# VectorE builds every one-hot row of the edge count, and ScalarE evicts the counts as two-byte tiles

### Which function is being tuned?

```python
def rgcn_conv(h, src, dst, edge_type, w_rel, w_root, bias):
    xw = jnp.einsum('nd,rde->rne', h, w_rel)            # 3 relations
    msg = xw[edge_type, src]
    onehot = jax.nn.one_hot(edge_type, NUM_REL, dtype=h.dtype)
    count = jax.ops.segment_sum(onehot, dst, num_segments=num_nodes)
    inv = jnp.where(count > 0, 1.0 / jnp.maximum(count, 1.0), 0.0)
    msg = msg * inv[dst, edge_type][:, None]
    agg = jax.ops.segment_sum(msg, dst, num_segments=num_nodes)
    return agg + h @ w_root + bias
...
    h = jnp.maximum(_layernorm(x, axis=-1), 0.0)        # 1250 nodes x 768
    h = jnp.concatenate([h, node_emb[node_type]], axis=-1)   # x 896
    for each of three layers: h = relu(rgcn_conv(h, ...))    # 896, 768, 768 out
    return x + h
```

### What was edited?

The keys are kept in f16. VectorE makes all four rows of a group, two main and two source; GpSimd has no part left. ScalarE makes no rows: it copies each counted PSUM bank to one of four f16 tiles in SBUF (`win_tmp`), and VectorE adds that tile to `counts`. The counting matmul waits for the eviction of the bank instead of the addition. ScalarE's round comes ahead of the weight split between the blocks, where it stood behind it before. The three column chunks of the gathering change from 417, 417, 416 to 416, 416, 418.

```diff
@@ -47,8 +47,8 @@
 BLOCKS = sum(T)
-CHUNKS = ((0, 417), (417, 417), (834, 416))
-CHUNK = 417
+CHUNKS = ((0, 416), (416, 416), (832, 418))
+CHUNK = 418
 BANK = 512
 H0_CHUNKS = tuple((c, min(BANK, N - c)) for c in range(0, N, BANK))
@@ -67,8 +67,7 @@
 LAST_WIN = N_PAD - WIN
 RING = 4
-ACT_SLOTS = (3,)
+TMP = 4
 FAR_STEPS = 7
 DVE_NORMS = 7
@@ -119,8 +118,7 @@
 STORE_CREDIT = 64
 RESID_CREDIT = 32
 DONE_CREDIT = 1
-SRC_CREDIT = 1
-SRC_B_CREDIT = 1
+TMP_CREDIT = TMP
@@ -267,19 +265,18 @@
         ring_src = flat_ih[:, RING * SUBS * WIN_COLS:RING * SUBS * (WIN_COLS + P)].rearrange(
             "p (s u c) -> p s u c", s=RING, u=SUBS)
         used = RING * SUBS * (WIN_COLS + P) // 2
-        keys_t = flat_i[0:SUB, used:used + 4 * SUBS * GROUPS].rearrange("p (a u g) -> p a u g", a=4, u=SUBS)
-        used += 4 * SUBS * GROUPS
+        keys_h = flat_i[0:SUB, used:used + 2 * SUBS * GROUPS].bitcast(F16).rearrange("p (a u g) -> p a u g", a=4, u=SUBS)
+        used += 2 * SUBS * GROUPS
         iota_h = flat_i[:, used:used + WIN_COLS // 2].bitcast(F16)
         used += WIN_COLS // 2
         row_i = flat_i[0:1, used:used + GROUPS].bitcast(I32)
         used += GROUPS
         most_i = flat_i[0:1, used:used + 1].bitcast(I32)
         far = flat_i[0:SUB, used + 2:used + 10]
-        ring_keys = flat_i[0:SUB, used + 10:used + 10 + RING]
-        gate = flat_i[0:SUB, used + 14:used + 15 + RING]
         shifts = flat_i[0:SUB, used + 20:used + 21]
         assert used + 21 <= RELS * N
-        src_squares = part[0:SUB, 0:RING * P // 2].bitcast(F16).rearrange("p (s c) -> p s c", s=RING)
+        win_tmp = h_b[:].rearrange("p a k n -> p (a k n)")[
+            :, 2 * N + NODE_TILES * RELS * P:2 * N + NODE_TILES * RELS * P + TMP * WIN_COLS].rearrange("p (s c) -> p s c", s=TMP)
         resid = flat_b[:, 0:2 * NODE_TILES * P].rearrange("p (s j c) -> p s j c", s=2, j=NODE_TILES)
@@ -292,10 +289,8 @@
         consts_made, counts_zeroed = sem("consts_made"), sem("counts_zeroed")
         keys_made, keys_turned, keys_kept = sem("keys_made"), sem("keys_turned"), sem("keys_kept")
         rows_made, rows_kept = sem("rows_made"), sem("rows_kept")
-        main_hot, src_hot, ring_keyed = sem("main_hot"), sem("src_hot"), sem("ring_keyed")
-        src_squared, src_hot_b = sem("src_squared"), sem("src_hot_b")
-        col_far, act_hot = sem("col_far"), sem("act_hot")
-        group_counted, group_added = sem("group_counted"), sem("group_added")
+        rows_hot = sem("rows_hot")
+        group_counted, group_evicted, group_added = sem("group_counted"), sem("group_evicted"), sem("group_added")
         far_hot, far_counted, far_added = sem("far_hot"), sem("far_counted"), sem("far_added")
         counts_done = sem("counts_done")
         degrees_ready, degrees_taken, inverted = sem("degrees_ready"), sem("degrees_taken"), sem("inverted")
@@ -429,21 +424,6 @@
                 normalise(pool, j).then_inc(x_normed, 1)
             join(2)
-            pool.wait_ge(keys_kept, 2)
-            with pool.Fori(0, GROUPS // RING) as it:
-                pool.wait_ge(src_hot, it * RING + SRC_CREDIT)
-                pool.tensor_copy(ring_keys, keys_t[:, 1, 0, bass.ds(it * RING, RING)]).then_inc(ring_keyed, 1)
-                pool.wait_ge(ring_keyed, it + 1)
-                pool.tensor_tensor(gate[:, RING:RING + 1], ident[0:SUB, 0:1], ident[0:SUB, 0:1], ALU.mult)
-                for slot in range(RING):
-                    g = it * RING + slot
-                    pool.wait_ge(group_counted, g + RING_CREDIT - RING + 1)
-                    pool.tensor_tensor(gate[:, slot:slot + 1], ident[0:SUB, 0:1], ident[0:SUB, 0:1], ALU.mult)
-                    pool.tensor_scalar(ring_src[0:SUB, slot, 0, :], iota_h[0:SUB, 0:P],
-                                       ring_keys[:, slot:slot + 1], None, ALU.is_equal).then_inc(src_hot, 1)
             for n in range(3, 7):
                 join(n)
@@ -453,8 +433,8 @@
             for a in range(4):
                 act.wait_ge(keys_turned, a + 1)
-                nc.scalar.activation(keys_t[:, a], trio[0:SUB, a % 2, a // 2, 0:SUBS * GROUPS].rearrange(
-                    "p (u g) -> p u g", u=SUBS), ACT.Copy).then_inc(keys_kept, 1)
+                turned = trio[0:SUB, a % 2, a // 2, 0:SUBS * GROUPS].rearrange("p (u g) -> p u g", u=SUBS)
+                nc.scalar.activation(keys_h[:, a], turned, ACT.Copy).then_inc(keys_kept, 1)
             act.wait_ge(consts_made, 7)
             for j in range(0, NODE_TILES, ZERO_TILES):
@@ -494,39 +474,22 @@
                     raw.rearrange("p (k e) -> p k e", k=ks), ACT.Copy, scale=sc[:, l, W_SCALE:W_SCALE + 1]
                 ).then_inc(w_hi, 1)
-            def source_rows(it, between=None):
-                act.wait_ge(src_hot_b, it * RING + SRC_B_CREDIT)
-                for slot in range(RING):
-                    g = it * RING + slot
-                    nc.scalar.activation(src_squares[:, slot, :], iota_h[0:SUB, 0:P], ACT.Square, scale=-1.0,
-                                         bias=keys_t[:, 1, 1, bass.ds(g, 1)]).then_inc(src_squared, 1)
+            def evict_round(it, between=None):
                 for slot in range(RING):
                     g = it * RING + slot
                     if slot == RING - 1 and between is not None:
                         between()
-                    act.wait_ge(src_squared, g + 1)
-                    act.wait_ge(group_counted, g + RING_CREDIT - RING + 1)
-                    row = ring_main[0:SUB, slot, SUBS - 1, :]
-                    if slot in ACT_SLOTS:
-                        nc.scalar.activation(row, iota_h[0:SUB, :], ACT.Abs, scale=-1.0,
-                                             bias=keys_t[:, 0, SUBS - 1, bass.ds(g, 1)]).then_inc(col_far, 1)
-                    nc.scalar.activation(ring_src[0:SUB, slot, 1, :], src_squares[:, slot, :], ACT.Relu, scale=-1.0,
-                                         bias=one[0:SUB]).then_inc(src_hot_b, 1)
-                    if slot in ACT_SLOTS:
-                        act.wait_ge(col_far, len(ACT_SLOTS) * it + ACT_SLOTS.index(slot) + 1)
-                        nc.scalar.activation(row, row, ACT.Relu, scale=-1.0, bias=one[0:SUB]).then_inc(act_hot, 1)
+                    act.wait_ge(group_counted, g + RING_CREDIT + 1)
+                    act.wait_ge(group_added, g + TMP_CREDIT - TMP + 1)
+                    nc.scalar.activation(win_tmp[:, slot % TMP, :], trio[:, 1, slot % 2, 0:WIN_COLS],
+                                         ACT.Copy).then_inc(group_evicted, 1)
             act.wait_ge(scales_ready, w_scaled_at(0))
             split_w(0, 0, 0, OWN_INC)
-            for n in range(ROUNDS_FIRST):
-                source_rows(n)
+            evict_round(0)
+            evict_round(1)
             split_w(0, 0, 1, IN0)
-            source_rows(ROUNDS_FIRST)
+            evict_round(2)
             def store(t):
@@ -597,26 +560,28 @@
                 if l == 0:
                     for b in range(EARLY):
-                        ahead = ROUNDS_FIRST + b * EARLY_ROUNDS + 1
+                        base = ROUNDS_FIRST + b * EARLY_ROUNDS
                         high_embeddings(b)
                         with act.Fori(0, NODE_TILES // 2 - 1) as jj:
                             for bank in range(2):
-                                source_rows(ahead + 2 * jj + bank, lambda: high_message(
+                                evict_round(base + 2 * jj + bank, lambda: high_message(
                                     0, b, 2 * jj + bank, bank, P, early_msgs[b]))
                         for j in range(NODE_TILES - 2, NODE_TILES):
-                            source_rows(ahead + j, lambda: high_message(
+                            evict_round(base + j, lambda: high_message(
                                 0, b, j, j % 2, P if j < NODE_TILES - 1 else LAST_ROWS, early_msgs[b]))
-                        ahead += NODE_TILES
-                        with act.Fori(ahead, ahead + K_TILES[0]) as it:
-                            source_rows(it)
-                        ahead += K_TILES[0]
+                        base += NODE_TILES
+                        with act.Fori(base, base + K_TILES[0]) as it:
+                            evict_round(it)
+                        base += K_TILES[0]
                         take_root(0, b, early_accs[b], 0)
                         if b:
+                            for it in range(base, ROUNDS):
+                                evict_round(it)
                             high_h(0, b - 1, early_accs[b - 1])
                         for half in range(2):
+                            if b < EARLY - 1:
+                                evict_round(base + half)
                             split_w(0, b + 1, half, in_before(0, b) + scans(0) * SCAN_INC + (half + 1) * OWN_INC)
-                            if b < EARLY - 1:
-                                source_rows(ahead + half)
                     high_h(0, EARLY - 1, early_accs[EARLY - 1])
```

(49 more changed lines are left out.)

### What did one profiled run look like?

One profiled execution on the slowest core, in us unless ns is written; L12 is line 12 of the kernel. 1 busy time (PEld: TensorE's weight loads), 2 busy tenths in 40 slices (PEclk: granted clock), 3 DMA queues, 4 the chain that ended last, 5 costly groups with the idle time before them and its releaser, 6 DMA issues.

```text
span 1654.0 us, 28583 instructions
## 1 busy us (share of the span) xinstructions
PE 1537.3 (93%) x8768; PEld 862.3 (52%) x8768; DVE 754.6 (46%) x1326; ACT 415.4 (25%) x742; POOL 160.2 (10%) x420
## 2 busy tenths in 40 slices
PE   1369698999999999999999999999999999999997
PEld 1224253555555555555565656555555655556564
DVE  6879797862434333334434242433333242333323
ACT  5678787012021202111111202020211112011110
POOL 2077776000000000000000000000000000000000
PEclk9669799999999999999999999999999999999998
DMA  6611110011120202020211111020301011020100
GB/s 227 214 39 46 39 39 7 0 38 45 38 63 20 64 18 82 19 63 20 64 31 52 44 38 60 23 63 19 96 3 54 16 54 44 25 69 0 44 15 16
DMA packets 96250, 79.07 MB, mean 48 GB/s; under 512 B 4194, under 2 KB 84720, under 8 KB 96216
## 3 DMA queue, kind: packets, MB, share of 16 engines
q1 hardware_dynamic: 88536, 74.80, 14.5%
q10 hardware_dynamic: 7680, 3.84, 0.8%
HBM read 74.79 MB, written 3.84 MB: 48 GB/s over the span
## 4 chain that ended last, share of the span: by engine, by line
PE 82%; POOL 8%; issue 6%; DVE 2%; ACT 1%; POOLq 0%; DMA 0%; DVEq 0%; SPq 0%
PE trio L1195 37%; PE pair L1140 33%; PE trio L1159 11%; POOL inv L445 5%; POOL inv L444 1%; ACT counts L462 1%; POOL h_b L323 1%; POOL inv L438 1%; DVE inv L956 0%; PE trio L1237 0%; PE trio L1320 0%; POOL inv L436 0%; PE pair L1186 0%; PE trio L1070 0%; DVE counts L784 0%
## 5 line engine op out<-in xcount | busy, mean ns | idle before, releaser
L1195 PE MATMUL trio<-counts,msg 128*128 (+2 forms) x3240 | 579.4, 339 | 0.5 <-DVE inv L952 0.5
L1195 PEld LDWEIGHTS trio<-counts,msg 128*128 (+2 forms) x3240 | 314.5, 97 | 262.0 <-issue 1.8
L1140 PE MATMUL pair<-w_split,h_a 128*128 128x384 f16 (+1 forms) x2340 | 401.0, 327 | 0.0
L1140 PEld LDWEIGHTS pair<-w_split,h_a 128*128 (+2 forms) x2340 | 230.9, 100 | 149.5 <-issue 10.8
L862 DVE SCALAR_TENSOR_TENSOR msg<-pair,sc,msg 128x384 f16<-128x384 f32 (+2 forms) x180 | 111.0, 617 | 430.4 <-ACT msg L551 428.6
L551 ACT ACTIVATE msg<-pair,sc 128x384 f16<-128x384 f32 (+2 forms) x180 | 104.6, 581 | 622.1 <-PE pair L1140 622.1
L965 DVE SCALAR_TENSOR_TENSOR part<-trio,sc,inv 128x417 f32<-128x417 f32 x171 | 111.5, 652 | 303.2 <-PE trio L1195 299.1
L1140 PE MATMUL pair<-w_split,h_b 128*128 128x384 f16 (+1 forms) x1260 | 205.7, 326 | 0.0
L1140 PEld LDWEIGHTS pair<-w_split,h_b 128*128 (+2 forms) x1260 | 126.6, 100 | 78.5
L1159 PE MATMUL trio<-h_a,w_split 128*128 128x417 f16 (+2 forms) x702 | 132.7, 340 | 0.0
L848 DVE SCALAR_TENSOR_TENSOR w_split<-w_raw,sc,w_split 128x2048 f16<-128x2048 f32 (+2 forms) x38 | 76.1, 2002 | 96.2 <-ACT w_split L492 94.6
(11 more groups left out here) (142 smaller groups left out, 707.7 us busy)
## 6 DMA issues: line engine op xcount, KB each, us to landing
w_raw<-in_L_gnn_w_rel_dram SPq DMA_DIRECT2D x39, 384.0 KB, 3.3
w_raw<-in_L_gnn_w_rel_dram SPq DMA_DIRECT2D x57, 256.0 KB, 3.3
w_raw<-in_L_gnn_w_rel_dram SPq DMA_DIRECT2D x39, 192.0 KB, 2.7
msg<-in_L_gnn_w_rel_dram SPq DMA_DIRECT2D x12, 448.0 KB, 5.4
w_raw<-in_L_gnn_w_root_dram SPq DMA_DIRECT2D x13, 384.0 KB, 3.8
w_raw<-in_L_gnn_w_root_dram SPq DMA_DIRECT2D x19, 256.0 KB, 4.6
w_split<-in_L_gnn_w_rel_dram SPq DMA_DIRECT2D x9, 448.0 KB, 5.4
h_b<-in_x_dram SPq DMA_DIRECT2D x6, 576.0 KB
```

What stands on the lines that cost most here:

```text
L1140: last = M.matmul(pair[0:rows, bank, 0:RELS * P], stationary, moving, start=(i == 0), stop=(i == len(passes) - 1))
L1195: last = M.matmul(trio[:, slot, c, 0:cw], msgs[pm][0:rows, bass.ds(j, 1), r * P:(r + 1) * P].rearrange("p j e -> p (j e)"), counts[0:rows, ...
```

### How long did it take before?

| what | value |
|---|---|
| time, median of 3 runs (lowest to highest) | 1656.19 us (1655.89 to 1656.49) |
| profiled execution: time, span | 1655.89 us, 1654.0 us |
| busy PE, DVE, ACT, POOL | 1537.3 (93%), 754.6 (46%), 415.4 (25%), 160.2 (10%) us |
| first and last addition into `counts` (L784) | 88.8 and 280.3 us from the start |
| mean granted TensorE clock | 0.972 |

### Did it help?

Run time stayed within half a per cent, up by 0.4%.

The changed kernel takes 1663.4 us (median of 5 runs, 1661.31 to 1664.24) against 1656.18 for the kernel before: ratio 1.004, 95% interval 1.0027 to 1.0053. It is slower by 7.2 us; 19 us were forecast.

A forecast was written before the change was run, and what follows sets the result against it. VectorE was taken to bound the count (88.8 to 280.3 us): 0.40 us added less 0.17 is 0.23 a group, 37 us in 160 groups; idle time takes 10, fewer GpSimd waits 8, leaving about 19, to 1675 us, range 1646 to 1700.

The forecast's parts named there:

- behind that, TensorE sets the end: After the count, from 280.3 us on, TensorE sets the kernel's end; no gain or loss was forecast there.
- VectorE bounds the count: Between 88.8 and 280.3 us VectorE has least room, busy 9.43 to 9.51 of 10 us; its load per group decides.
- The price of a source row: In each group of the count, a 128-column source row costs VectorE about 0.17 us start to start, 0.34 for two.
- The shorter addition: In each group of the count, the addition of two-byte tiles takes 0.35 us instead of 0.51, some 0.17 less.
- The load: VectorE's added work in the count: net 0.23 us a group, 37 us in 160 groups.
- the slack: VectorE's idle 5% of some 190 us in the count takes up 10 us of the added work.
- the rival: In the count, without GpSimd's stretching, a group fits under 0.91 us; kernel about 1643 us; faster by over 0.2%: chance 0.23.

### Why the direction was right and the size wrong

**The main cause.** The slowdown of 7.2 us is the difference of two effects. VectorE sets the pace of the count now, and four one-hot rows and an addition take it 1.05 us a group from start to start, where it had 0.88 on average; this costs 14.0 us with the chunks equal (the kernel before with the new column chunks took 1649.4 us, the changed kernel 1663.4; other pairs of runs give 12 to 15). The new chunks, 416, 416 and 418 columns instead of 417, 417 and 416, give back 6.6 us: the stretch from the first to the last of the 57 gatherings takes 1323.30 us instead of 1329.88. With the old chunks put back alone, the changed kernel took 1669.5 us and the stretch 1329.87. The keys in f16 show no effect of their own (half of the 360-column rows take 0.22 us from start to start in both kernels). Moving ScalarE's round ahead of the weight split was not tested alone; the two rounds there take 18.3 us before and 19.0 after.

**The step that failed: "behind that, TensorE sets the end".** The forecast put the whole change into the stretch of the count and took the part behind it, where TensorE sets the pace, as it was. TensorE does set it, but something changed there: the diff changes the columns of every matmul of the gathering and of the root passes. The 57 gatherings, some 10.7 us each, take 614 us of the kernel back to back: 0.107 us less in each, 1%, is 6.1 us, and the root matmuls give 0.6, together half of what the count lost. The sum had no term for it. Without the new chunks the time would have been 1669.5, by the run with the old ones: 13.3 us slower, where 19 were forecast.

**VectorE bounds the count: right for the changed kernel, half right for the one before.** Beside root passes VectorE went from 9.51 to 10.00 busy of 10 us. With the first source row left out of all but the first four groups the kernel took 1644.2 us, 19.2 less, though every eviction, addition and wait stayed. But the forecast compared VectorE with TensorE alone. Before, GpSimd was as full beside the root passes (9.49 of 10 us), and from 100 to 280 us TensorE's weight loads and matmuls waited 34.3 us for its rows, against 19.2 for VectorE's rows and additions (6.5 and 12.7).

**The price of a source row: right.** Forecast 0.17 us from start to start for 128 columns, between a one-column and a 360-column instruction; measured 0.16 (262 ns in duration, more than the estimated 0.20, but the next one starts 0.1 us before it ends).

**The shorter addition: right.** Forecast 0.17 us less; measured 0.16 less, 0.285 on average from start to start against 0.443. With the additions taken out of PSUM again the kernel took 1682.9 us, so the two-byte addition and ScalarE's eviction are worth 19.5 us. The Trainium skill, "VectorE: DVE Perf Modes", section "The perf-mode tier table (the rule you actually need)", gives an addition of two two-byte tiles in SBUF two elements a cycle, and one with a PSUM operand a single one. The trace agrees in the groups whose window of `counts` starts at an even column, 0.36 us against 0.52; in the others, 88 of the 160, the two-byte addition lasted 0.47.

**The load was oversized, the slack about right.** Forecast were 37 us more work for VectorE, of which its idle time would take up 10 and the waits for GpSimd in the first rounds would give back 8. Between the first addition and the last VectorE's busy time grew by 25.1 us (167.9 to 192.9), its idle time took up 9.0 (23.6 to 14.6), and of the 8 us only 1.7 came, by an earlier first addition: 14.3 us at the last addition, 14.9 at the first gathering. The forecast load was 12 us too large and the forecast gain 6 us too large; the two errors partly cancel, so it is in part luck that this came so near to 19. By stretches, 8.8 us came in the 14 rounds beside root passes, where VectorE alone sets the pace (52.1 to 60.9 us), and 7.3 in the 20 beside messages, where TensorE has nearly as much to do.

**GpSimd's work stretches VectorE's rows: the rival's mechanism was there, and too small to decide.** The strongest way to a faster kernel was said to be that GpSimd's work stretches VectorE's instructions, and that without it four rows and an addition fit into less than 0.91 us. VectorE's 360-column rows did get shorter: from start to start 0.25 us on average before, nearly a quarter of them above 0.26, and 0.22 after, one of them above 0.26. In the kernel before, a pair of VectorE's rows ran first beside GpSimd's one-column step, and another then beside its source row (start, us, instruction):

```profile
254.36 0.52 DVE L778 TENSOR_SCALAR inv<-inv 125x360 f16<-125x360 f16 x2
254.43 0.28 POOL L444 TENSOR_TENSOR inv<-ident 125x1 f32<-125x1 f32 x1
254.69 0.67 POOL L445 TENSOR_SCALAR inv<-inv 125x128 f16<-125x128 f16 x1
254.80 0.55 DVE L784 TENSOR_TENSOR counts<-counts,trio 128x360 f32 x1
...
255.94 0.64 DVE L778 TENSOR_SCALAR inv<-inv 125x360 f16<-125x360 f16 x2
256.11 0.62 POOL L445 TENSOR_SCALAR inv<-inv 125x128 f16<-125x128 f16 x1
256.50 0.56 DVE L784 TENSOR_TENSOR counts<-counts,trio 128x360 f32 x1
```

Two rows took 0.44 us and then 0.56. In the whole count of that kernel, rows beside no work of GpSimd lasted 0.30 us (38 of them), rows beside its source row alone 0.34 (102). So the main rows of a group cost only 0.01 us more after the change where 0.06 was forecast, 8 of the 12 us by which the load came out smaller. A group still takes 1.05 us, and the 1643 us of that rival were out of reach. With the first source row given back to GpSimd in the changed kernel the stretching came back: VectorE's 360-column row 0.25 us from start to start, its source row 0.19 instead of 0.16, GpSimd's row 736 ns instead of the 645 of before. TensorE's weight loads and matmuls waited 61.8 us for it, and the time was 1662.0 us and not the 1644.2 of leaving the row out.

The Trainium skill, "SBUF — State Buffer", section "Who interferes with whom", says that a VectorE instruction with two inputs in SBUF contends with a GpSimd instruction that reads SBUF, and that VectorE in a two-port mode, which such a one-input row can enter, contends with GpSimd too, the later one being blocked for the whole of the other. The trace agrees for the rows: in the run with the row given back, GpSimd's row took 0.60 us on average beside no row of VectorE (30 times) and 0.78 beside at least 0.1 us of them (107 times). It shows nothing of the kind for the addition, which has two inputs in SBUF there and lasted 0.40 us beside GpSimd's row and away from it. That an instruction is blocked for the whole length of the other can't be read from these rows.

### What carries over to other kernels?

Go through a diff for every size that it changes, and price the small ones by the stretch they run in: a column more or less in matmuls that are issued thousands of times back to back was worth half as much here as the rearranged stage. Where one engine is busy without a gap, count its instructions from start to start, per unit of work, and on average over the stretch; that sum gave the runs without a source row and with the addition out of PSUM to within 2 and 5 us. Look for a second engine that is as full as the first before calling one the bottleneck. Giving a row to another engine is worth what it takes from the busy one only if the two don't get in each other's way.

### What did the runs show of the hardware that was not expected?

- TensorE's pace over `counts` depends on the chunks of columns that it reads, and follows odd lengths and odd starts of two-byte rows, which were not separated: 10.57 us a relation for 416, 416 and 418 (all even), 10.68 for 417, 417 and 416 (two odd lengths, one odd start), 10.71 for 417, 416 and 417 (two odd lengths, two odd starts). The sum of the columns is 1250 each time. 0.11 us over the 60 matmuls of a relation is 1.8 ns each.
- The two-byte addition depends on where its window of 12 columns starts in `counts`: 0.36 us on average in the 72 groups whose window starts at an even column, 0.47 in the 88 with an odd one. The addition out of PSUM shows hardly any of this, 0.52 and 0.53. From start to start that is 0.26 against 0.30 us on average, so part of the addition's gain is lost in more than half of the groups.
- A run's count can differ by nearly 2 us with the same instructions: the first relation was taken at 310.92 us in the kernel before and at 312.67 and 312.66 in its two versions with other chunks. Prices of the count are good to about that.
